# Two streams of a graph network on one core: the common order of their steps is redrawn

### What is the reference?

```python
def reference(x, adj, ...):
    h = relu(layernorm(x)); x = x + L0(h, adj)   # 8-head attention, masked by adj ("heads")
    h = relu(layernorm(x)); x = x + L1(h, adj)   # three layers of:
    #     scores = leaky_relu(si[:, None] + sj[None, :] + attn_b); masked softmax
    #     h = layernorm(x + attn @ x);  ff = gelu(h @ W1 + b1) @ W2 + b2
    #     x = layernorm(h + ff)
    h = relu(layernorm(x)); x = x + L2(h, adj)   # softmax of products, elu
    h = relu(layernorm(x)); x = x + L3(h, adj)   # rank-one scores, softmax, elu
    return x
```

### What was edited?

Only the string `ORDER` changes. No instruction's work changes; where the steps stand in the engines' queues does.

```diff
-ORDER = ("22220220202202022202220202222022220020202020022020022210011011011011011010101000",
-         "10000001000101001010000001001000011101111101111111101011111110001111111001000101",
-         "10100010111010111011010111000000001000100000000000000100001001101111111111101110",
-         "11011111111111010010010001011011000101011011101110011100000000100000010000000000",
-         "10010000010101111111111110111111111111011011011001001000001100000000001101101111",
-         "10110111111111010100001001000101100011111001101011111111")
+ORDER = ("22020222222022222020222222200022002002200022002002002202100100010000001010000011",
+         "11111001011101111001010000110000100111111010111111110111111111111110000100100101",
+         "01010001110110111011101011100000000000001000000000000110000000111111110111111110",
+         "11101111111110010110001001010110100101011011110110011100000000000100000000001000",
+         "01010000001111110111111111111111011110111101011001001000001100000000011010101111",
+         "11001111111111010100010010000101110011011001101011111111")
```

More of the change, by code:

```diff
@@ L110 @@
 QUERY_UNIT = 16.0
-ORDER = ("22220220202202022202220202222022220020202022020022210011011011011011011010101000",
-         "10000001000101001010000001001000011101111101111111101011111110001111111001000101",
-         "10100010111010111011010111000000001000100000000000000100001001101111111111101110",
-         "11011111111111010010010001011011000101011011101110011100000000100000010000000000",
-         "10010000010101111111111110111111111111011011011001001000001100000000001101101111",
-         "10110111111111010100001001000101100011111001101011111111")
+ORDER = ("22020222222022222020222222200022002002200022002002002202100100010000001010000011",
[4 more added lines that the diff above has]
+         "11001111111111010100010010000101110011011001101011111111")
 def build(nc, x, adj, Wq, Wk, Wv, Wo, attn_w, attn_b, W1, b1, W2, b2, g1, beta1, g2, beta2,
```

### What did one profiled run look like?

One profiled execution on the slowest core, in us unless ns is written; L12 is line 12 of the kernel. 1 busy time (PEld: TensorE's weight loads), 2 busy tenths in 40 slices (PEclk: granted clock), 3 DMA queues, 4 the chain that ended last, 5 costly groups with the idle time before them and its releaser, 6 DMA issues. The chain is left out here.

```text
span 435.8 us, 7701 instructions; the slowest of 8 cores (433.4 to 435.8 us)
## 1 busy us (share of the span) xinstructions
PE 376.1 (86%) x2674; PEld 241.6 (55%) x2674; DVE 313.1 (72%) x911; ACT 248.7 (57%) x452; POOL 109.2 (25%) x144
## 2 busy tenths in 40 slices
PE   6889998999799189999759999949999998989775
PEld 5433242264237066756647675738766675757664
DVE  5898764726536958487798767699647659879777
ACT  2415446544873383555857554767745535765785
POOL 4330330415200154360415452033120202021100
PEclk9989999999999769999989999997999999999899
DMA  8368879494000035000031200000000000000002
GB/s 218 120 137 219 257 144 236 53 150 138 2 2 2 0 49 146 0 2 2 0 97 12 40 0 2 0 2 0 3 2 0 2 2 1 2 0 2 3 0 98
DMA packets 22662, 23.35 MB, mean 54 GB/s; under 512 B 7120, under 2 KB 18528, under 8 KB 22368
## 3 DMA queue, kind: packets, MB, share of 16 engines
q1 hardware_dynamic: 18288, 19.57, 16.7%
q0 software_dynamic: 4208, 3.28, 5.5%
q10 hardware_dynamic: 128, 0.02, 0.0%
HBM read 22.96 MB, written 3.15 MB: 60 GB/s over the span
## 5 line engine op out<-in xcount | busy, mean ns | idle before, releaser
L1717 DVE TENSOR_TENSOR arena<-g_full,arena 128x512 f16<-128x512 f32 x48 | 33.2, 697 | 46.7 <-ACT g_full L1395 30.4
L1395 ACT ACTIVATE arena<-U,b_col 128x512 f16<-128x512 f32 x48 | 32.9, 686 | 48.3 <-PE U L442 40.5
L423 POOL TENSOR_TENSOR rstd<-ve,minus_half 128x4 f32<-128x4 f32 x20 | 20.9, 1046 | 156.6 <-DVE mean_neg L562 156.5
L1256 ACT ACTIVATE arena<-U 128x512 f32<-128x512 f32 x64 | 35.9, 595 | 31.8 <-PE U L835 31.8
L440 PE MATMUL Y<-weights_hi,arena 128*128 128x256 f16 x192 | 52.4, 273 | 1.8 <-DVE arena L1717 1.8
L442 PE MATMUL Y<-weights_hi,arena 128*128 128x256 f16 x192 | 52.4, 273 | 0.0
L441 PE MATMUL Y<-weights_lo,arena 128*128 128x256 f16 x192 | 52.4, 273 | 0.0
L440 PE MATMUL G<-arena 128*128 128x256 f16 x160 | 45.0, 281 | 2.8 <-DVE arena L1762 1.7
L441 PE MATMUL G<-arena 128*128 128x256 f16 x160 | 44.8, 280 | 0.0
L442 PE MATMUL G<-arena 128*128 128x256 f16 x160 | 44.7, 279 | 0.0
L440 PE MATMUL U<-hT_hi,weights_hi 128*128 128x512 f16 x112 | 43.2, 386 | 0.7 <-DVE hT_lo L1485 0.3
(11 more groups left out here) (272 smaller groups left out, 916.6 us busy)
## 6 DMA issues: line engine op xcount, KB each, us to landing
arena<-in_L_gnn_W SPq DMA_DIRECT2D x5, 1024.0 KB, 6.9
weights_hi<-in_L_gnn_W POOLq DMA_DIRECT2D x6, 512.0 KB, 8.2
qk_parts<-arena SPq DMA_DIRECT2D x8, 256.0 KB, 6.2
arena<-qk_parts SPq DMA_DIRECT2D x12, 128.0 KB, 3.4
x<-in_x SPq DMA_DIRECT2D x2, 512.0 KB, 7.5
z<-in_adj SPq DMA_DIRECT2D x1, 1024.0 KB, 9.9
probs<-in_adj SPq DMA_DIRECT2D x1, 1024.0 KB, 5.0
mask_self<-in_L_gnn_W SPq DMA_DIRECT2D x1, 1024.0 KB, 13.6
```

Of the source, the lines that this page charges most:

```text
L423: nc.gpsimd.tensor_tensor(rstd[:, s, :], ve[:, s, :], minus_half[:, :], ALU.pow)\
L1256: nc.scalar.activation(PT[:, i % (2 * HG), :], U[i % 2][:, :], ACT.Exp, scale=SCALE)\
L1395: nc.scalar.activation(dst, U[c % 2][:, :], ACT.Gelu, bias=b1_col[:, l, c:c + 1]).then_inc(g_ready[s], 1)
L1717: v.tensor_tensor(GL[:, c % RING, :], G32[:, c % 2, :], GH[:, c % RING, :], ALU.subtract)\
```

### How long did it take before?

| | before |
|---|---|
| time, median of 3 runs | 437.13 us |
| span of the profiled execution, slowest core | 435.8 us |
| spans of the 8 cores | 433.4 to 435.8 us |
| PE busy | 376.1 us (86%) |
| DVE busy | 313.1 us (72%) |
| ACT busy | 248.7 us (57%) |
| POOL busy | 109.2 us (25%) |

### What did the forecast say?

TensorE was taken to carry the kernel but starve behind the heads, losing some 14 us: 9 us saved less about 4 us of waiting, net 5, taken as 4.5, gives 432.6 us, range 428.5 to 437.5.

### Did it help?

The edit cost 1.8% of the run time.

The change makes the kernel slower: 444.95 us (median of 4 runs, 443.64 to 445.72) against 436.83 us before (435.91 to 437.58). The ratio is 1.0183, with a 95% interval of 1.0159 to 1.0207. The forecast was 432.6 us, in a range of 428.5 to 437.5.

The account below looks back on a forecast made before the run.

Parts of the forecast that it names:

- the stages behind the redrawn part around the heads: Later stages, claimed nearly unchanged in order; they may swallow a part of the 5 us net gain, so 4.5 us.
- stream 1's burst of exponentials: At b8 and b10 TensorE waits in order for one table load and two exponentials, 2.7 us, with issue about 4 us.
- The saving: Behind the heads, 140 to 160 us: of TensorE's 14 us lost about 5 remain, so 9 us saved.
- The sum for the front: Around the heads: 9 us saved less about 4 us of waiting at the exponentials, net gain 5 us.
- a little: Stream 0's own norm and turn: about 5 us of loss remain, with a little at half clock.
- The two added loads: ScalarE table loads around the four exponentials, 2 x 1.28 us; the second passes beneath queued transposes and aggregation.
- The way to the other side: Burst b5 to b11 becomes an 8 us serial chain, clock falls, heads slowed: 14 us lost, 439 us; slower 0.18.

### Why was the prediction wrong?

The kernel was forecast to gain 4.5 us and lost 8.1 (436.83 to 444.95 us). Two steps of the prediction failed. It gave the stages behind the redrawn part around the heads half a microsecond, and they hold most of the loss. And it gave back 4 us at stream 1's burst of exponentials, where the traces show more than twice as much. Of the 12.4 us between forecast and result, about 7 lie in that first part and 5.4 behind it: with the first 105 of the 456 steps alone in the new order (the front, to the end of stream 0's first feed-forward) the kernel took 439.56 us.

**The main cause of the loss** lies where the prediction did not look. It took the stages behind the front as nearly unchanged in order, worth a fraction of a microsecond; in fact 88 of the 351 digits there differ. In two places, the end of stream 0's feed-forward on VectorE (row scaling and score products) had moved ahead of the first lower half of stream 1's GELU, for which TensorE's down products wait. With these two moves made alone in the old order the kernel took 443.11 us, against 437.41 beside it; with them alone taken back in the new order it took 440.75 us, against 444.95. They are worth 5.7 us in the one and 4.2 in the other. In the first of these runs TensorE waited 2.1 and 2.5 us at these places instead of 0.8, on every core, and in the 5 us behind each the mean granted clock was 0.66 on the slowest core, as the clock was at 1.2 GHz for part of them, which is 1.7 us more each time. With the old order in front and the new one behind it, the time was 445.21 us: the rear alone is as slow as the whole.

**What held.** Vector work of stream 1 did starve TensorE behind the heads, and taking it out of the way brought stream 0's first GELU forward by 12.1 us (161.4 to 149.3 us). The saving was sized well: counted as time without a matmul plus half of the busy time at 1.2 GHz (means over the cores), TensorE lost 13.9 us before and 5.5 after between the heads' last add and that GELU, 8.4 less where 9 had been forecast. The heads themselves end 1.0 us later, which the sum did not have.

**The sum for the front** set against this saving 4 us at the burst of exponentials, 5 net. With the new order in front alone the kernel was 2 us slower (439.56 against 437.41). The term of 4 us is the one that failed: between stream 0's first and last GELU TensorE lost 0.1 us before and 9.3 after, 6.2 of them without a matmul and 3.1 by the clock. Two things were missing in it.

First, GpSimd's splits of the next layer's weights, which had run behind stream 1's score products, now ran beside them: products of 0.42 us took 0.88, two tiny operations 0.51 and 0.58 us instead of 0.17, and all of them stand on the chain of scores, exponentials and transposes. The 26 instructions of VectorE up to stream 1's first row maximum took 9.1 us with the splits beside them and 5.5 without, on the slowest cores. With the splits put off (and with them the loads of the weights behind), the same front took 433.45 us, 4.0 us faster than the old order, and TensorE lost 5.5 us between stream 0's first and last GELU, where it lost 9.8 without that (means over the cores). The time is near the forecast, but it is another kernel's.

The Trainium skill states in "SBUF — State Buffer", section "Who interferes with whom", that a VectorE instruction with two inputs in SBUF contends with a GpSimd instruction that reads SBUF. The traces agree: product and split both have two SBUF inputs, and a product takes 0.88 us beside a split and 0.42 us without one.

Second, the hole was not closed but cut into pieces, and the clock fell in them. Before, the low clock lay mostly on time in which TensorE was idle anyway and cost 2.6 us; after, it lay on full matmul work and cost 4.6, where the prediction had "a little".

**The wait at the burst and the table loads.** In the whole change TensorE waited 4.9 us for stream 1's exponentials in the slowest core, against the 4 forecast, but the working behind the 4 us was not what happened, and the nearness of the two is luck. They had been put together from one table load and two exponentials on ScalarE. With Relu in stream 0's first feed-forward, and so without that load, TensorE still waited 4.6 us there, for the row maxima; with the splits put off and the load in place it waited 2.9. The two added loads are there, 1.28 us each. Without any load in the stretch, the front took 438.62 us instead of 439.56, which the noise hardly parts; the stretch itself was 2.4 us shorter, but a load came back before stream 1's first GELU, with a wait of 1.4 us. The Trainium skill gives about 1283 ns for a load in "ScalarE: Activation LUTs", section "What ACT_TABLE_LOAD costs", and the trace's loads are 1283 ns each.

**The way to the other side** that the prediction named was a serial chain at the burst, heads slowed by the steps among them, 14 us lost in new places of the front, and 439 us. The front alone came close to that (439.56 us, 15.5 us lost, heads 1.0 us later), though its chain was lengthened by GpSimd, which had not been named. The further 5.4 us are the rear's.

What stays open: the other moves in the rear, about 1.2 us behind the new front and 2.1 behind the old one, were not traced to a place; nor why front and rear cost less together than one by one (8.1 us, against 2.2 and 7.8); nor how much of the 6.1 us between the two fronts comes from the later loads of weights that go with the later splits.

### What carries over to other kernels?

Where all engines follow one common order, read every place that differs, also the ones of a single step: ask for each which short instruction that feeds the full engine now stands behind a long one on another queue. A wait of 2 us on TensorE can cost nearly twice that, since the clock may fall on the full work behind it (2.1 us of waiting and 1.7 us by the clock here, on some cores). And when work is moved in time, look at what the other engines do at the new time: two engines that never met before may slow each other. Last, when an experiment takes something away, look in its trace whether it comes back elsewhere, as the table load did.

### What did the runs show of the hardware?

A VectorE product that shares its time with GpSimd can be held much longer than twice. In the kernel before, on one core, of the two products of L1592, both of the same shape, one took 0.41 us and one 4.96:

```profile
L1592 DVE CUSTOM_DVE_ANT_0 z<-beta_bc,a_bc x2: 414/2689/4964, 164.1 to 170.6; 128x256 f32<-128x256 f32 x2
```

Over that time GpSimd ran seven splits in one go, one every 0.63 us:

```profile
164.37 4.43 POOL L699 TENSOR_TENSOR weights_lo<-arena,weights_hi 128x256 f16<-128x256 f32 x7
```

Two of the 8 cores show this. On the other six neither product took more than 0.89 us, and the seven splits took 5.56 to 6.00 us. So with the same program now the one engine and now the other is held more; the traces don't show what decides it. It can reach TensorE: on this core the next lower half of a GELU came late, and TensorE waited 0.9 us for it at 170 us. On no other core did it wait there.
